# The last iteration of a two-lane recurrent stage gets an order of its own

## The edit

In the last iteration, lane 0's first closing square on ScalarE (`end_square1`) is emitted ahead of the last chunk's sigmoids of lane 1's last layer. What follows that iteration is a list of its own, `TAIL`, instead of another walk through `ORDER`. In it the closing steps of lane 0 stand among lane 1's last mix and norm, and one load of the Ln/Exp table serves both. To that end two steps are split in two: `end_square1` into the square and the addition (`end_add1`), `wf` into products and eviction (`wf_out`). In `wf` the product with the centring matrix now comes before the wait for the scaled tile `xf`, and waits for the Ln that reads the bank last (`end_ln`); this holds in every iteration.

```diff
--- before.py
+++ after.py
@@ -269,7 +269,7 @@
                     lag, below = 0, l
                     nxt, above = (0, l + 1) if l < NL - 1 else (-1, 0)
                 other = 1 - u
-                extras = {0: (["end_square1"], ["end_stat1"], ["end_scale"], ["wf"], []),
+                extras = {0: (["end_square1", "end_add1"], ["end_stat1"], ["end_scale"], ["wf", "wf_out"], []),
                           1: (["end_square2"], ["end_stat2"], ["end_out"], [], []),
                           2: (["load1"], [], ["load2"], [], ["load3"]),
                           3: ([], [], [], [], [])}[l]
@@ -283,10 +283,20 @@
                 ORDER += [("rec", 0, u, l, 2), ("pre", nxt, other, above, 0), ("sigmoids", 0, u, l, 0)] + own[4]
                 waiting = [("pre_stat", nxt, other, above, 0)]
 
+        u0, u1, top = 0, U - 1, NL - 1
+        TAIL = [("mix", u1, top, 0), ("mix", u1, top, 1), ("end_add1", u0, 0, 0), ("mix", u1, top, 2), ("post_square", u1, top, 0),
+                ("tables", u0, 0, 0), ("end_stat1", u0, 0, 0), ("post", u1, top, 0), ("end_scale", u0, 0, 0), ("wf", u0, 0, 0),
+                ("gain", u1, top, 0), ("end_square1", u1, 0, 0), ("wf_out", u0, 0, 0), ("end_add1", u1, 0, 0), ("end_square2", u0, 0, 0),
+                ("end_stat1", u1, 0, 0), ("end_scale", u1, 0, 0), ("end_stat2", u0, 0, 0), ("wf", u1, 0, 0), ("end_out", u0, 0, 0),
+                ("wf_out", u1, 0, 0), ("end_square2", u1, 0, 0), ("end_stat2", u1, 0, 0), ("end_out", u1, 0, 0)]
+
         def run(engine, step):
 
-            def peeled(i):
+            def peeled(i, tail=False):
                 for kind, lag, u, l, c in ORDER:
+                    last = tail and (lag, u, l) == (0, U - 1, NL - 1)
+                    if last and (kind, c) == ("rec", KI - 1):
+                        step("end_square1", i, 0, 0, 0)
                     if 0 <= i - lag < ITER:
                         step(kind, i - lag, u, l, c)
             for i in (-1, 0):
@@ -294,8 +304,10 @@
             with engine.Fori(1, ITER - 1) as i:
                 for kind, lag, u, l, c in ORDER:
                     step(kind, i - lag, u, l, c)
-            for i in (ITER - 1, ITER):
-                peeled(i)
+
+            peeled(ITER - 1, tail=True)
+            for kind, u, l, c in TAIL:
+                step(kind, ITER - 1, u, l, c)
 
         def at(i, where):
 
@@ -421,9 +433,11 @@
                             pe.wait_ge(ln_ready[u].sem, ln_ready[u].after(i + 1, 1))
                         squares(u, end_stat[u])
                     elif kind == "wf":
+
+                        pe.wait_ge(end_ln[u].sem, end_ln[u].after(i, 1))
+
+                        mm(ps_stat[u][:, :], const["centre"][:, :], group_in(u, i), start=True, stop=False)
                         pe.wait_ge(xf_ready[u].sem, xf_ready[u].after(i, KH))
-
-                        mm(ps_stat[u][:, :], const["centre"][:, :], group_in(u, i), start=True, stop=False)
                         for k in range(KH):
                             last = mm(ps_stat[u][:, :], wf[:, k, :], xf[:, k, :], start=False, stop=(k == KH - 1))
                         last.then_inc(wf_mm[u].sem, 1)
@@ -468,7 +482,8 @@
                             act.nop(nofuse=True)
                             f(sq[u][:, m, :], hidden_chunk(u, i, m), ACT.Square).then_inc(sq_ready[u].sem, 1)
                     elif kind in ("pre", "post"):
-                        nc.scalar.preload_act_table_set(LN_EXP)
+                        if not (kind == "post" and (u, l) == (U - 1, NL - 1) and at(i, ITER - 1)):
+                            nc.scalar.preload_act_table_set(LN_EXP)
 
                         if kind == "post":
                             act.wait_ge(xn_ready[u].sem, xn_ready[u].after(i, KH * (l + 1)))
@@ -490,6 +505,8 @@
                         f(sighid[r][:, :], ps_hid[r][:, :], ACT.Sigmoid, bias=bhg_c[:, l, c:c + 1]).then_inc(hid_ready.sem, 1)
                     elif kind == "sigmoids":
                         nc.scalar.preload_act_table_set(SIGMOIDS)
+                    elif kind == "tables":
+                        nc.scalar.preload_act_table_set(LN_EXP)
                     elif kind == "end_square1":
                         act.wait_ge(h_ready[u].sem, h_ready[u].after(i, KH * QN))
                         act.nop(nofuse=True)
@@ -499,7 +516,7 @@
                         act.wait_ge(first_mm[u].sem, first_mm[u].after(i, m + 1))
                         act.nop(nofuse=True)
                         f(hidden_chunk(u, i, m), ps_stat[u][:, :], ACT.Identity, bias=bp_c[:, m:m + 1]).then_inc(first_ready[u].sem, 1)
-                    elif kind == "wf":
+                    elif kind == "wf_out":
                         act.wait_ge(wf_mm[u].sem, wf_mm[u].after(i))
                         f(total[u][:, :], ps_stat[u][:, :], ACT.Identity, bias=bf_c[:, 0:1]).then_inc(total_ready[u].sem, 1)
                     elif kind == "end_stat1":
@@ -590,7 +607,7 @@
                         q = 2 * l + (kind == "post_square")
                         dve.wait_ge(sq_ready[u].sem, sq_ready[u].after(i, KH * (q + 1)))
                         add_squares(u, sq_summed)
-                    elif kind == "end_square1":
+                    elif kind == "end_add1":
                         dve.wait_ge(end_sq[u].sem, end_sq[u].after(i, 1))
                         add_squares(u, end_summed)
                     elif kind == "pre":
```

## The program it belongs to

```python
def rmsnorm(x, gamma, dim):
    n = jnp.sqrt(jnp.sum(x * x, axis=-1, keepdims=True))
    return x / jnp.maximum(n, 1e-12) * dim ** 0.5 * (gamma + 1.0)
...
h = x @ Wp + bp                                   # 128 -> 256
for i in range(L):                                # L = 4, DI = 384
    xn = rmsnorm(h, g1[i], HID)
    hg = xn @ Whg[i] + bhg[i]
    hid, gate = (hg[..., :DI], hg[..., DI:])
    log_coeffs = -jax.nn.softplus(gate)
    log_values = -jax.nn.softplus(-gate) + log_g(hid)
    ...
    gru = out_scan[:, 1:, :] @ Wo[i] + bo[i]
    h = gru + h
    h = rmsnorm(h, g2[i], HID) + h
h = rmsnorm(h, gf, HID)
return h @ Wf + bf
...
x = _layernorm(x + _L0_attn_ref(x, ...), axis=-1)
```

## Baseline

| what | before |
|---|---|
| median of 3 runs | 1909.03 us (1908.49 to 1919.2) |
| profiled execution, its own time | 1915.3 us |
| span of the profiled execution | 1913.4 us |
| TensorE matmul busy | 1666.6 us, 87% |
| VectorE busy | 1266.2 us, 66% |
| ScalarE busy | 1204.2 us, 63% |
| GpSimd busy | 478.5 us, 25% |
| last write of the recurrent stage | 696.28 us |

### Profiler output for the unedited kernel

How to read it: one execution, slowest core, us unless ns; L and a number is a source line. 1 busy time by engine, 2 the same in 40 slices (tenths; PEclk the granted TensorE clock), 3 DMA queues, 4 the chain that set the end, 5 groups by cost and what they waited for, 6 DMA issues and landing times. The chain is left out here.

```text
span 1913.4 us, 28911 instructions
## 1 busy us (share of the span) xinstructions
PE 1666.6 (87%) x10515; PEld 952.9 (50%) x10515; DVE 1266.2 (66%) x1719; ACT 1204.2 (63%) x2565; POOL 478.5 (25%) x396
## 2 busy tenths in 40 slices
PE   5999999999999865888776878999999999589976
PEld 2344444444343322666654534656666666356655
DVE  2777777777777729798727444566666666388864
ACT  3787777777777624788862344555655556267764
POOL 2111011111111105777610001222222223145540
PEclk9999999999999955899985678999999999789997
DMA  3000000000000021000000000000000000000001
GB/s 127 1 12 1 1 6 24 0 0 0 0 0 1 0 47 30 5 5 8 2 2 0 1 0 1 1 1 1 1 1 1 1 1 1 7 8 8 2 1 45
DMA packets 30529, 16.99 MB, mean 9 GB/s; under 512 B 8545, under 2 KB 29246, under 8 KB 30398
## 3 DMA queue, kind: packets, MB, share of 16 engines
q1 hardware_dynamic: 27710, 10.52, 2.1%
q10 hardware_dynamic: 2688, 4.72, 0.7%
HBM read 13.14 MB, written 2.10 MB: 8 GB/s over the span
## 5 line engine op out<-in xcount | busy, mean ns | idle before, releaser
L2090 POOL TENSOR_TENSOR self_probs<-self_probs,self_rz 128x1024 f32<-128x1024 f32 x64 | 121.4, 1897 | 516.9 <-DVE self_rz L2118 516.9
L536 POOL TENSOR_SCALAR gru_decay<-gru_zgate 128x512 f32<-128x512 f32 x96 | 75.5, 786 | 570.0 <-ACT gru_zgate L489 544.0
L2065 ACT ACTIVATE self_probs<-self_scores,self_neg 128x128 f32<-128x128 f32 x512 | 181.8, 385 | 16.6 <-DVE self_neg L2113 16.6
L402 PE MATMUL gru_gate<-gru_xn,gru_whg 128*128 128x512 f32 x384 | 182.5, 598 | 3.5 <-DVE gru_xn L582 3.5
L406 PE MATMUL gru_hid<-gru_xn,gru_whg 128*128 128x512 f32 x384 | 181.3, 594 | 0.0
L414 PE MATMUL gru_out<-gru_y,gru_wo 128*128 128x512 f32 x384 | 178.1, 599 | 0.7 <-DVE gru_y L610 0.7
L1235 ACT ACTIVATE x_pt<-x_turned 77x512 f32<-77x512 f32 x256 | 137.4, 586 | 62.1 <-PE x_turned L1126 60.8
L1126 PE MATMUL x_turned<-const_ident,x_probs 128*77 128x128 f32 x1024 | 142.8, 283 | 24.0 <-POOL x_probs L1284 12.5
L1126 PEld LDWEIGHTS x_turned<-const_ident,x_probs 128*77 128x77 f32 x1024 | 115.3, 150 | 76.3 <-POOL x_probs L1284 27.1
L605 DVE SCALAR_TENSOR_TENSOR gru_ghid<-gru_hid,gru_half_c,gru_sighid 128x512 f32<-128x512 f32 x96 | 71.8, 747 | 114.8 <-ACT gru_sighid L490 114.6
L1359 DVE TENSOR_REDUCE x_m<-x_scores 128x16 f32<-128x1232 f32 x64 | 91.5, 1430 | 45.8 <-PE x_scores L1115 40.8
(11 more groups left out here) (377 smaller groups left out, 3567.9 us busy)
## 6 DMA issues: line engine op xcount, KB each, us to landing
gru_whg<-in_L_attn_Whg ACTq DMA_DIRECT2D x4, 768.0 KB, 9.2
x0e_ctx_in<-in_ctx SPq DMA_DIRECT2D x16, 154.0 KB
gru_xin<-in_x SPq DMA_DIRECT2D x8, 256.0 KB, 2.8
out<-moe_y SPq DMA_DIRECT2D x8, 256.0 KB, 2.3
gru_wo<-in_L_attn_Wo ACTq DMA_DIRECT2D x4, 384.0 KB, 10.3
selfe_raw<-in_L_attn_Wq SPq DMA_DIRECT2D x1, 512.0 KB, 4.3
selfe_raw<-in_L_attn_Wk SPq DMA_DIRECT2D x1, 512.0 KB, 5.5
selfe_raw<-in_L_attn_Wv SPq DMA_DIRECT2D x1, 512.0 KB, 6.7
```

The source lines that it names most:

```text
L402: mm(ps_gate[n % 2][:, :], whg[:, l, k, DI + c * P:DI + (c + 1) * P], xn[u][:, k, :], start=(k == 0), stop=(k == KH - 1))
L2065: last = f(probs[n % 2][:, a, jj, :], ps_s[n % 2][:, a, jj * T:(jj + 1) * T], ACT.Exp, bias=neg[n % 2][:, a, jj:jj + 1], accum_out=z[n % 2 ...
L2090: pool.tensor_tensor(probs[n % 2][:, :, :, :], probs[n % 2][:, :, :, :], whole, ALU.mult).then_inc(pn_ready.sem, 1)
```

## On the chip

Change in run time: -1.1%.

| what | before | after |
|---|---|---|
| median | 1909.03 us (1907.26 to 1919.2, 5 runs) | 1884.8 us (1884.23 to 1896.74, 5 runs) |
| ratio, 95% interval | | 0.9891 [0.9861, 0.9921] |
| profiled execution, its own time | 1915.3 us | 1896.74 us |
| span of the profiled execution | 1913.4 us | 1894.5 us |
| last write of the recurrent stage | 696.28 us | 673.95 us |

The kernel became faster by 24.2 us, with an interval of 15 to 27 us. In the two traces the recurrent stage ends 22.3 us sooner (696.28 - 673.95).

A forecast was written before the change was run, and what follows sets the result against it. The prediction took a serial chain through ScalarE, VectorE and TensorE, with no engine full, to bound the recurrent stage's end. It summed 1909 - 10 (stage's end) - 2 (loop) = 1897 us, range 1890 to 1904 us.

The forecast's parts named there:

- 10 us at the end of the stage: End of the recurrent stage: lane 1's chain ends at 686.8 us, 9.5 us sooner, plus 0.5 us for the centring product.
- 2 us in the iterations: In the loop: the hoisted centring product removes TensorE waits, 4.7 us or less to be had, counted as 2 us.
- 0.5 us for the hoisted product: Closing steps: the 2.08 us centring product skips the scaled tile's wait, but lane 0's last statistic precedes it; only 0.5 us.
- The discount: In the loop: part of the 4.7 us or less will turn into other waits, so only 2 us is counted.
- Lane 0's moved square: Last layer, ScalarE: the square needs 1.05 us and should fit a wait for TensorE.
- one more slice of 47.8 us: Cross-attention: earlier start keeps TensorE's clock at 5 tenths instead of 8, costing up to 29 us; over 1% slower: 0.04.

## Afterwards

### Why the prediction was wrong

The forecast was 1897 us with a range of 1890 to 1904 us; the kernel took 1884.8 us, and 1888.2 us when it was measured once more. The direction was right; the two largest terms, 10 us at the end of the stage and 2 us in the iterations, were too small.

**The main cause of the gain is the end of the recurrent stage: from the start of the last scan to the last write it takes 23.74 us instead of 38.46 us, 14.7 us less, in both traces of the changed kernel. Of these, 9.4 us are two stops in lane 1's chain that the new order takes out; 5.2 us are the work between the stops, most of it because TensorE now keeps its full clock there.** Another 5.7 us come from the iterations before it. Together 20.4 us, and that is inside both measured intervals (15 to 27 us, and 12 to 25 us in the second measurement).

- *Lane 1's chain, the one that ends last, costs 5.44 + 6.80 + 0.59 + 4.91 = 17.74 us once its two stops are out, and with 0.5 us for the hoisted product 10 us go.* The mechanism and the size of the stops were right. Lane 1's square waited 6.35 us, and the square of its total 3.15 us, for steps of lane 0 that ScalarE had ahead of them in program order; of these 9.5 us 9.4 went. The step that failed is the price of the work: 12.52 us instead of 17.74 us. The durations of the old chain were carried over as they stood, but they were durations at half clock. TensorE had been busy 9.92 of the 10 us up to the last scan; then the old order left it idle for 2.3, 3.3, 2.5 and 2.9 us between products, and the granted clock fell to half (0.83, 0.80 and 0.52 in three windows of 10 us). In the new order lane 0's products lie in lane 1's gaps, the clock stays full until the last products, and a product of 512 columns takes 1.13 us instead of 2.08 us. With the order left as it was and only six added products that nothing reads put into TensorE's waits, the closing steps fell from 38.46 to 33.46 us: the two stops kept their 9.5 us, and the work fell from 17.74 to 13.22 us (the other 0.5 us lie ahead of lane 1's last hidden state). So the clock alone is worth 4.5 us of the work, and it follows from what TensorE is given to do. With the new order but the centring product back behind the scaled tile, the work took 13.90 us. Of the 5.2 us the clock has therefore 3.8 to 4.5 us, and the hoisted product the other 0.7 to 1.4 us.

  The Trainium skill, "TensorE: Matmul & The Clock Gate", Part 1, says of this clock: "the default state is throttled, and activity releases the throttle." The run with the six added products agrees: more work, the same order, a granted clock of 1.00, 0.83, 1.00 and 0.92 in the four windows of the closing steps instead of 0.83, 0.80, 0.52 and 0.68.

- *The hoisted product gives 2 us in the iterations: at most 4.7 us of waits are there, and part of them will turn into other waits.* It gave 5.6 to 5.7 us, more than the bound. With the hoist alone, first scan to last shrank from 614.94 to 609.37 us; with the new order alone it stayed at 614.89 us. TensorE is busy about 96% of the time there (143.3 of the 150 us from 300 to 450 us), so little else can limit, and the six waits that the trace showed (4.7 us in all, 0.9 us the longest) came back as six steps of 0.85 to 1.05 us. Why the steps are a little longer than the waits was not followed up. TensorE's waits for the sums of squares stayed at 21 us: no wait took the place of those that went. The discount was argued from nothing in the profile, and it was wrong.

- *The hoist adds only 0.5 us at the end.* It adds 1.4 us on top of the new order (25.12 to 23.74 us), and 2.4 us in the old order at half clock (2.9 us from 38.46 to 35.54 us, of which 0.5 us lie ahead of the first hoisted product there).

- *Lane 0's moved square fits a wait of ScalarE in the last layer.* Right: ScalarE's next sigmoid still starts when the product behind it is done, and the last scan stands where it would without it (614.89 us after the first one with the new order alone, 614.94 us before).

- *The cross-attention may keep a low clock for one more slice of 47.8 us.* Not seen: counted from the end of the recurrent stage, its first two stretches of 47.8 us had a granted clock of 0.57 and 0.73 before, and of 0.57 and 0.77 in both traces after.

What the stage does not account for is the difference between the two measurements of the same changed kernel (24.2 us and 19.4 us between medians); their intervals overlap, so it may be noise. What the traces show is how far executions differ outside the stage's end. In the first traced execution of the changed kernel, the slowest of its five, 1.9 us came from a full clock at start-up that the second trace did not have. More lies behind the stage, in code that no run changed. From the end of the stage's last write to the start of the last write of the tile network, two stages on, it took 438.5 us before, 442.7 us in the first trace after, 432.2 us in the second, and 426.0, 428.4 and 430.0 us in the three other runs; from there to the end of the program's last write on VectorE it took 773 to 774 us in all six. The granted clock goes with it, as windows over that part show, of the longest (from 673.95 to 1118 us) and of the shortest (with the hoist alone, 687.63 to 1115 us). A mean clock of 0.78 goes with 443 us, and one of 0.81 with 426 us; that the clock is the reason was not tested. Whether the new end of the recurrent stage shifts this clock in the mean is not shown: it would have to be told from executions that have no trace.

### What to carry to other kernels

Durations of matmuls in a serial stretch belong to the clock that this stretch was granted; before carrying them into an estimate of a denser order, read the granted clock there, and price the products again at the rate that the dense part of the same kernel shows. A wait of an engine that is otherwise always busy (143.3 of 150 us here) can be worth its full length (5.6 us came back for 4.7 us here), if what is put into it needs nothing that comes later. When two chains close side by side, walk the order of each engine's queue and look for work of one chain that waits behind a step of the other: here a square that was ready waited 6.35 us behind an eviction.

### What the runs showed that was not expected

- Six products that nothing reads made the kernel before faster: its closing steps fell from 38.46 to 33.46 us, and its median from 1907.59 to 1900.93 us (ratio 0.9962, 0.9936 to 0.9988).
- Two traces of the same kernel differ in the clock of the first load: the same product took 1.13 us in one and 2.07 us in the other, which moved all that followed by 1.9 us and more. The Trainium skill, "TensorE: Matmul & The Clock Gate", Part 1, says that the count of slow matmuls at a kernel's start varies from run to run; these traces agree.
- Behind the change, the cross-attention and the tile network took between 426.0 and 442.7 us in six traces of unchanged code. That spread of 16.7 us is close to the size of the whole gain, so a difference of under 10 us in this kernel is better read from the traces of the stage than from a few timed runs.
